# Rounding to FP4 levels by adding large constants, and a product released by the scales

## The edit

Before, the level came from seven comparisons in eight passes over the data: two `tensor_scalar` passes, with constants alone, and six `scalar_tensor_tensor` passes, which read a second tensor. After, a value is rounded to halves, wholes or twos by adding 1.5 x 2^22, 1.5 x 2^23 or 1.5 x 2^24 and taking the constant off again. The part up to 2 is rounded to halves, the part between 2 and 4 to wholes, the part above 4 to twos, and the three are summed: four `tensor_scalar` passes and two `scalar_tensor_tensor` passes. The levels are then in whole units, so GpSimd multiplies the signs by the scale itself and not by half of it; the pass that halved the scales is gone, and GpSimd's product waits for the scales. The reciprocals of the scales are multiplied by 1 - 2^-24, with a drain before and behind, so that ties go down as in the reference.

```diff
+HALVES, WHOLES, PAIRS_OF = 1.5 * 2 ** 22, 1.5 * 2 ** 23, 1.5 * 2 ** 24
+BELOW_ONE = 1.0 - 2.0 ** -24
-def fp4_levels(nc, dve, x, xabs, nb, b, halved, absed):
+def fp4_levels(nc, dve, x, xabs, nb, b, scale_out, absed):
...
     nc.vector.tensor_reduce(bm, x, AX.X, ALU.max, apply_absolute_value=True)
     dve.drain()
-    nc.vector.tensor_scalar(sc, bm, 1.0 / 6.0, 1e-12, ALU.mult, ALU.max)
+    nc.vector.tensor_scalar(sc, bm, 1.0 / 6.0, 1e-12, ALU.mult, ALU.max).then_inc(scale_out, 1)
     dve.drain()
-    nc.vector.tensor_scalar(hs, sc, 0.5, None, ALU.mult).then_inc(halved, 1)
     nc.vector.reciprocal(rc, sc)
+    dve.drain()
+
+    nc.vector.tensor_scalar(rc, rc, BELOW_ONE, None, ALU.mult)
     dve.drain()
     absed()
     nc.vector.tensor_tensor(out=ab, in0=xabs, in1=bcast(rc, FB), op=ALU.mult)
     dve.drain()
 
-    nc.vector.tensor_scalar(lev, ab, 5.0, 2.0, ALU.is_gt, ALU.mult)
-    nc.vector.tensor_scalar(up, ab, 1.75, None, ALU.is_gt)
-    for mid in (3.5, 2.5):
-        dve.drain()
-        nc.vector.scalar_tensor_tensor(out=lev, in0=ab, scalar=mid, in1=lev, op0=ALU.is_gt, op1=ALU.add)
+    nc.vector.tensor_scalar(up, ab, 2.0, 4.0, ALU.max, ALU.min)
+    nc.vector.tensor_scalar(lev, ab, 2.0, HALVES, ALU.min, ALU.add)
     dve.drain()
-    nc.vector.scalar_tensor_tensor(out=lev, in0=lev, scalar=2.0, in1=up, op0=ALU.mult, op1=ALU.add)
-    for mid in (1.25, 0.75, 0.25):
-        dve.drain()
-        nc.vector.scalar_tensor_tensor(out=lev, in0=ab, scalar=mid, in1=lev, op0=ALU.is_gt, op1=ALU.add)
+    nc.vector.tensor_scalar(up, up, WHOLES, WHOLES, ALU.add, ALU.subtract)
+    nc.vector.tensor_scalar(ab, ab, 4.0, PAIRS_OF, ALU.max, ALU.add)
+    dve.drain()
+    nc.vector.scalar_tensor_tensor(out=lev, in0=lev, scalar=HALVES, in1=up, op0=ALU.subtract, op1=ALU.add)
+    dve.drain()
+    nc.vector.scalar_tensor_tensor(out=lev, in0=ab, scalar=PAIRS_OF + 6.0, in1=lev, op0=ALU.subtract, op1=ALU.add)
     dve.drain()
...
                         pool.wait_ge(sign, upto(d))
                         pool.wait_ge(hv, upto(d))
-                        nc.gpsimd.tensor_tensor(out=t[:, :, :], in0=t[:, :, :], in1=bcast(buf["hs"][:, 0:nb], FB),
+                        nc.gpsimd.tensor_tensor(out=t[:, :, :], in0=t[:, :, :], in1=bcast(buf["sc"][:, 0:nb], FB),
                                                 op=ALU.mult).then_inc(out, 1)
```

More of the change, by code:

```diff
@@ L752, in full_attention_pass @@
         s_ps, e_sb, pv_done = k.sem("s_ps"), k.sem("e_sb"), k.sem("pv_done")
-        halved, signed = k.sem("halved"), k.sem("signed")
+        scale_out, signed = k.sem("scale_out"), k.sem("signed")
         o_sb, o_tp, o_out = k.sem("o_sb"), k.sem("o_tp"), k.sem("o_out")
@@ L892, in _ @@
                     split(n, qt)
-            pool.wait_ge(halved, 1)
-            nc.gpsimd.tensor_tensor(out=fp4.sg[:, :, :], in0=fp4.sg[:, :, :], in1=bcast(fp4.buf["hs"][:, :], FB),
+            pool.wait_ge(scale_out, 1)
+            nc.gpsimd.tensor_tensor(out=fp4.sg[:, :, :], in0=fp4.sg[:, :, :], in1=bcast(fp4.buf["sc"][:, :], FB),
                                     op=ALU.mult).then_inc(signed, 1)
@@ L1066, in round_weights @@
             def round_weights():
-                fp4_levels(nc, dve, fp4.ws[:, :, :], fp4.ax[:, :, :], fp4.n, fp4.buf, halved, lambda: None)
+                fp4_levels(nc, dve, fp4.ws[:, :, :], fp4.ax[:, :, :], fp4.n, fp4.buf, scale_out, lambda: None)
                 dve.wait_ge(signed, 1)
@@ L1160, in rounding @@
         self.buf = {n: k.sb("w_" + n, [P, self.n, FB]) for n in ("ab", "lev", "up")}
-        self.buf.update({n: k.sb("w_" + n, [P, self.n]) for n in ("bm", "sc", "rc", "hs")})
+        self.buf.update({n: k.sb("w_" + n, [P, self.n]) for n in ("bm", "sc", "rc")})
         self.moves = [(self.ws[0:m, o + j * nbx:o + (j + 1) * nbx, :].rearrange("p a b -> p (a b)"), src[j * P:j * P + m, :])
@@ L1165, in rounding @@
         self.moves.append((self.ws[:, 6 * nbx:, :].rearrange("p a b -> p (a b)"), a["L0_ffn_w_down"]))
-def fp4_levels(nc, dve, x, xabs, nb, b, halved, absed):
+HALVES, WHOLES, PAIRS_OF = 1.5 * 2 ** 22, 1.5 * 2 ** 23, 1.5 * 2 ** 24
+BELOW_ONE = 1.0 - 2.0 ** -24
+def fp4_levels(nc, dve, x, xabs, nb, b, scale_out, absed):
     ab, lev, up = b["ab"][:, 0:nb, :], b["lev"][:, 0:nb, :], b["up"][:, 0:nb, :]
-    bm, sc, rc, hs = (b[n][:, 0:nb] for n in ("bm", "sc", "rc", "hs"))
+    bm, sc, rc = (b[n][:, 0:nb] for n in ("bm", "sc", "rc"))
     nc.vector.tensor_reduce(bm, x, AX.X, ALU.max, apply_absolute_value=True)
     dve.drain()
-    nc.vector.tensor_scalar(sc, bm, 1.0 / 6.0, 1e-12, ALU.mult, ALU.max)
+    nc.vector.tensor_scalar(sc, bm, 1.0 / 6.0, 1e-12, ALU.mult, ALU.max).then_inc(scale_out, 1)
     dve.drain()
-    nc.vector.tensor_scalar(hs, sc, 0.5, None, ALU.mult).then_inc(halved, 1)
     nc.vector.reciprocal(rc, sc)
+    dve.drain()
+    nc.vector.tensor_scalar(rc, rc, BELOW_ONE, None, ALU.mult)
     dve.drain()
@@ L1208, in fp4_pass @@
                "up": k.sb("up", [P, CH * NBH, FB])}
-        for n in ("bm", "sc", "rc", "hs"):
+        for n in ("bm", "sc", "rc"):
             buf[n] = k.sb(n, [P, CH * NBH])
@@ L1231, in fp4_pass @@
         momented, rooted = k.sem("momented"), k.sem("rooted")
-        halved_x, signs_x, signed_x, xq_sb = (k.sem(n) for n in ("halved_x", "signs_x", "signed_x", "xq_sb"))
-        halved_h, signs_h, signed_h, hq_sb = (k.sem(n) for n in ("halved_h", "signs_h", "signed_h", "hq_sb"))
+        scale_out_x, signs_x, signed_x, xq_sb = (k.sem(n) for n in ("scale_out_x", "signs_x", "signed_x", "xq_sb"))
+        scale_out_h, signs_h, signed_h, hq_sb = (k.sem(n) for n in ("scale_out_h", "signs_h", "signed_h", "hq_sb"))
         x_ps, x_T = k.sem("x_ps"), k.sem("x_T")
@@ L1383, in step @@
             def step(c, p):
-                for sign, hv, out, t, d, nb in ((signs_x, halved_x, signed_x, sgx, c, CH * NBX),
-                                                (signs_h, halved_h, signed_h, sg, c - 1, CH * NBH)):
+                for sign, hv, out, t, d, nb in ((signs_x, scale_out_x, signed_x, sgx, c, CH * NBX),
+                                                (signs_h, scale_out_h, signed_h, sg, c - 1, CH * NBH)):
                     if has(d, NC):
@@ L1420, in step @@
                     dve.drain()
-                    fp4_levels(nc, dve, blocks(xn[:, :, :]), axx[:, :, :], CH * NBX, buf, halved_x,
+                    fp4_levels(nc, dve, blocks(xn[:, :, :]), axx[:, :, :], CH * NBX, buf, scale_out_x,
                                lambda: dve.wait_ge(absed_x, upto(c)))
@@ L1436, in step @@
                     dve.drain()
-                    fp4_levels(nc, dve, blocks(h[:, :, :]), ax[:, :, :], CH * NBH, buf, halved_h,
+                    fp4_levels(nc, dve, blocks(h[:, :, :]), ax[:, :, :], CH * NBH, buf, scale_out_h,
                                lambda: dve.wait_ge(absed_h, upto(c - 1)))
```

## What the kernel has to compute

```python
def fp4_quant_dequant(x):
    xb = x.reshape(shape[:-1] + (shape[-1] // BLOCK, BLOCK))       # BLOCK = 16
    scale = jnp.max(jnp.abs(xb), axis=-1, keepdims=True) / 6.0
    scale = jnp.maximum(scale, jnp.float32(1e-12))
    xn = xb / scale
    idx = jnp.searchsorted(_MID, jnp.abs(xn))    # [0.25, 0.75, 1.25, 1.75, 2.5, 3.5, 5.0]
    q = _GRID[idx] * jnp.sign(xn) * scale        # [0, 0.5, 1, 1.5, 2, 3, 4, 6]
    return q.reshape(shape)

def fp4_linear(x, w):
    return jnp.einsum('bsk,nk->bsn', fp4_quant_dequant(x), fp4_quant_dequant(w))

gate = fp4_linear(x, w_gate)                     # 128 -> 352
y = fp4_linear(x, w_up)
return fp4_linear(jax.nn.silu(gate) * y, w_down) # 352 -> 128
```

## Where the time went without the edit

| | before |
|---|---|
| median of 3 executions | 1992.35 us |
| lowest, highest | 1992.13, 2115.37 us |
| the profiled execution | 1992.04 us |
| its span, slowest core (core 4) | 1990.2 us |
| spans of the eight cores | 1979.7 to 1990.2 us |
| busy PE, DVE, ACT, POOL | 83%, 73%, 72%, 29% |
| mean granted clock of that core | 0.918 |

### Profiler output for the unedited kernel

One profiled execution on the slowest core, in us unless ns is written; L12 is line 12 of the kernel. 1 busy time (PEld: TensorE's weight loads), 2 busy tenths in 40 slices (PEclk: granted clock), 3 DMA queues, 4 the chain that ended last, 5 costly groups with the idle time before them and its releaser, 6 DMA issues. The chain is left out here.

```text
span 1990.2 us, 51972 instructions; the slowest of 8 cores (1979.7 to 1990.2 us)
## 1 busy us (share of the span) xinstructions
PE 1650.1 (83%) x21213; PEld 966.2 (49%) x21213; DVE 1457.4 (73%) x2218; ACT 1427.2 (72%) x2672; POOL 577.7 (29%) x937
## 2 busy tenths in 40 slices
PE   4279999999999995345899659955899999999996
PEld 2012222222222223233788547743577777777775
DVE  6489999999999947985454435534787887878872
ACT  2059999999999994222566427753699998989985
POOL 3001001001110000110000130004778777777771
PEclk9579999999999996577999879987999999999997
DMA  3200000001000002002100230001010101010000
GB/s 97 68 4 2 2 8 28 2 1 34 2 1 2 1 1 44 0 0 73 25 3 3 50 66 2 2 20 56 2 36 23 37 13 48 23 36 24 2 3 8
DMA packets 57981, 42.50 MB, mean 21 GB/s; under 512 B 26420, under 2 KB 53496, under 8 KB 56976
## 3 DMA queue, kind: packets, MB, share of 16 engines
q1 hardware_dynamic: 57476, 38.38, 7.2%
q10 hardware_dynamic: 268, 0.79, 0.1%
HBM read 34.01 MB, written 5.05 MB: 20 GB/s over the span
## 5 line engine op out<-in xcount | busy, mean ns | idle before, releaser
L1050 DVE TENSOR_REDUCE fa_mxb<-fa_pM 128x2 f32<-128x1024 f32 x512 | 593.3, 1217 | 40.2 <-PE fa_pM L929 39.6
L1038 ACT ACTIVATE fa_pexp<-fa_pS 128x512 f32<-128x512 f32 x1024 | 542.0, 597 | 31.5 <-PE fa_pS L967 17.5
L979 PE MATMUL fa_pO<-fa_pexp,A_vst 128*32 128x256 f32 x4096 | 331.7, 392 | 8.0 <-ACT fa_oS L1029 5.8
L929 PE MATMUL fa_pM<-A_kst,A_qst 51*128 51x512 bf16 x1024 | 266.3, 397 | 50.3 <-DMA A_kst<-k_parts 32.5
L967 PE MATMUL fa_pS<-A_qst,A_kst 51*128 51x512 bf16 x1024 | 285.4, 387 | 2.7 <-ACT A_qst L1017 1.8
L967 PEld LDWEIGHTS fa_pS<-A_qst,A_kst 51*128 51x128 bf16 x1024 | 71.8, 93 | 233.4 <-ACT fa_pexp L1038 190.8
L2315 POOL TENSOR_TENSOR D_qc<-D_qc,D_qs 128x256 f32<-128x256 f32 x256 | 177.8, 727 | 2.6 <-DVE D_ss L2217 2.5
L875 POOL CAST fa_mpart<-fa_mx 128x4 bf16<-128x4 f32 x64 | 12.4, 194 | 549.5 <-DVE fa_mx L1054 549.5
L979 PEld LDWEIGHTS fa_pO<-fa_pexp,A_vst 128*32 128x32 f32 x4096 | 84.6, 108 | 177.9 <-issue 111.3
L1942 PE MATMUL D_pj<-D_wqk,D_xs 128*128 128x512 f32 x256 | 139.0, 632 | 4.7 <-DVE D_xs L2204 2.6
L2350 POOL TENSOR_TENSOR D_qn<-D_qc,D_rn 128x512 f32<-128x512 f32 x128 | 129.5, 1043 | 0.2 <-POOL D_qc L2315 0.2
(11 more groups left out here) (295 smaller groups left out, 3318.1 us busy)
## 6 DMA issues: line engine op xcount, KB each, us to landing
D_wqk<-L_ffn_Wqkv SPq DMA_DIRECT2D x6, 1024.0 KB, 5.2
D_wv<-L_ffn_Wqkv SPq DMA_DIRECT2D x6, 512.0 KB, 5.8
D_wo<-L_ffn_Wo SPq DMA_DIRECT2D x6, 512.0 KB, 4.1
D_w<-L_ffn_W SPq DMA_DIRECT2D x6, 341.0 KB
A_qst<-q_parts SPq DMA_DIRECT2D x28, 64.0 KB
A_kst<-k_parts SPq DMA_DIRECT2D x14, 128.0 KB
q_parts<-sp_parts SPq DMA_DIRECT2D x4, 384.0 KB, 2.8
k_parts<-sp_parts SPq DMA_DIRECT2D x12, 128.0 KB, 2.7
```

What stands on the lines that cost most here:

```text
L929: last = nc.tensor.matmul(pair_bank(i)[:, r, :], qst[rows, gi % 2, jj, q0:q0 + P], kst[rows, gi % 2, jj, kb * 512:(kb + 1) * 512], start=T ...
L979: last = nc.tensor.matmul(pO[32 * j:32 * j + 32, cols], vst[:, n // NQ % 2, kt, j, :], pe_[:, kt % 2, j, cols], start=(kt == 0 and half == ...
L1038: nc.scalar.activation(pe_[:, kt % 2, j, :], score_bank(place["scores", n, kt, j]), ACT.Exp, scale=float(HD0) ** -0.5).then_inc(e_sb, 1)
L1050: nc.vector.tensor_reduce(mxb[:, qt, 2 * jj:2 * jj + 2, kb], pair_bank(i), AX.X, ALU.max).then_inc(max_sb, 1)
```

## A guess before measuring

VectorE was taken to bound the feed-forward, its passes almost without a gap. Hidden values 20 us plus inputs 4.5, less 1.2 and 0.5, gave 23 us saved: 1969 us, range 1962 to 1976.

## Measured

The kernel now needs 1.3% less time.

| | before | after |
|---|---|---|
| median | 1992.24 us | 1966.03 us |
| ratio, 95% interval | | 0.9866 [0.9854, 0.9878] |
| profiled execution, its slowest core | 1992.04, 1990.2 us (core 4) | 1966.16, 1964.4 us (core 3) |
| spans of the eight cores | 1979.7 to 1990.2 us | 1952.8 to 1964.4 us |
| feed-forward stage, mean of the cores | 155.5 us | 129.6 us |

A forecast was written before the change was run, and what follows sets the result against it.

The forecast's parts named there:

- The price of the passes: VectorE, hidden call of 1,408 elements: 0.89 us a pass with constants, 1.66 with a second tensor; new six about 6.9 us.
- The hidden values: Four feed-forward rounding calls on 1,408 elements per partition: 11.9 us down to about 6.9, 5.0 less each, 20 us.
- the small costs: Scaling of the reciprocals net of the halving, 1.2 us in eight calls, and 0.5 us subtracted besides; GpSimd wait 0 to 2.
- The weights: One rounding call on 1,120 elements: its 4 us give nothing, since VectorE then waits 11.39 us for TensorE.
- The inputs: Four calls on 512 elements, 2.2 us less each; two count, 4.5 us; the last turns into a wait, third half a microsecond.
- The release of the product: Hidden calls: ScalarE's signs, not the scales, release GpSimd's 2.59 us product; VectorE's wait beside it, about 2 us, stays.
- The way to the other side: Constant passes hold out worse against GpSimd, low clock reaches into the next stage: 23 us and 5 more eaten, 1997 us.

## Looking back

### Why the prediction was right, and which term was too small

**Main cause.** The kernel became 26.2 us faster (1992.24 to 1966.03 us) because VectorE, which bounds the feed-forward stage, does the rounding in six passes for eight, and only two of the six read a second tensor, where six of the eight did. The stage shrank from 155.5 to 129.6 us. With the comparison passes put back alone, everything else of the change kept, it took 155.7 us again. Of the gain, 15.6 us come from the kind of the passes and 10.3 from their number, with all else in the change: with the same six passes made to read a second tensor each, for inputs and hidden values, the stage took 145.2 us.

**The price of the passes** was read off right. The prediction took 0.89 us for a pass with constants and 1.66 for one with a tensor at 1,408 elements; both kept their price (0.89 and 1.63 us), though the operations in them are others. The six passes of a hidden call last 6.87 us, forecast as 6.9. The Trainium skill, "VectorE: DVE Perf Modes", the perf-mode tier table, states that `tensor_scalar` on fp32 in SBUF runs at 2x and `tensor_tensor` at 1x, since the second read port is taken by the second tensor. The traces agree: 0.89 us for a `tensor_scalar` pass against 1.62 to 1.63 for a `tensor_tensor` pass. The `scalar_tensor_tensor` passes take 1.62 to 1.63 too, even where their second tensor is one broadcast column.

**The hidden values** were to give 5.0 us in each of four calls, 20 us, less the small costs. With the old passes put back for the hidden values alone the stage grew by 20.3 us: 19.5 us in the four calls and 0.8 in the waits between them. The path was right: next to none of this term turned into a wait.

**The weights** were to give nothing, and did. Their call became 4.1 us shorter, the wait for TensorE behind it grew from 11.39 to 15.51 us, and the time ahead of the stage stayed at 754 to 760 us.

**The inputs** are the term that was too small. The prediction counted two of the four calls at 2.2 us, 4.5 us in all. It granted the third half a microsecond, which its sum does not hold, and the fourth nothing, since VectorE already waited for TensorE there. With the old passes put back for the inputs alone the stage grew by 6.5 us. In the mean of the eight cores this is made up as follows (an input call is taken from its maxima to its product with the signs):

| part of the stage, us | comparisons back for inputs | changed | difference |
|---|---|---|---|
| first and second input call | 17.22 | 12.76 | 4.46 |
| from there to the hidden maxima of the third chunk's step, with the third input call in it | 35.85 | 33.60 | 2.25 |
| fourth input call and the waits behind it, up to the hidden maxima | 10.44 | 10.22 | 0.22 |
| the rest | 72.56 | 72.98 | -0.42 |

The first two calls gave what was forecast, and so did the fourth within 0.2 us: its waits for TensorE's up projection grew from 0.15 to 2.00 us. The stretch with the third call gave 2.25 us, as much as the call became shorter (2.23). That call was followed by a new wait, as forecast (0 to 0.93 us), but the step that failed is that TensorE's work was taken as fixed. On seven cores the first chunk's last wait for the up projection, which stands ahead of the third call, fell from 1.7 to 1.8 us to 0.7 to 1.2. On core 0 that wait stayed at 1.61 us, and in the third chunk's step TensorE's chain from the first transpose to the end of the last up projection took 11.6 us, where it took 12.2 to 12.7 on the others. The stretch is nearly as long either way: 33.8 us on core 0, 33.6 on each of the others. How much either place would give alone is not shown. A whole step on the slowest cores is no measure of it: the fourth chunk's, from the first gate product to the hidden maxima, fell from 12.83 to 12.18 us there, by 0.65, but by 0.2 in the mean of all cores.

**The small costs** were put at 1.2 us for the scaling net of the halving, and at 0.5 for waits beside GpSimd that move: 1.7 us in all. With the comparisons back everywhere and only the early release, the lost halving and the scaling kept, the stage is 0.3 us longer than before the change. This term was too large by 1.4 us and the inputs' too small by 2.0; both errors go the same way, and make up most of the 3 us between the 23 that were forecast and the 25.9 of the stage.

**The clock in the first chunk's step.** On those seven cores TensorE's matmuls started ahead of that wait at the higher of the two clock levels. Before (core 4), TensorE had been idle for 5.22 us, and a pair of up projections, on 352 columns, takes 1.54 us and the next pairs 1.38; the granted clock from 784.70 to 786.20 us was 0.50, which is 1.2 GHz:

```profile
784.72 1.54 PE L1288 MATMUL fp_pu<-fp_wu,fp_xqT 128*128 128x352 f32 x2 [5.22 <-DVE fp_h L1409]
786.05 1.38 PE L1284 MATMUL fp_pg<-fp_wg,fp_xqT 128*128 128x352 f32 x2
```

After (core 3), the idle time in front of the same pair is 2.30 us, most of the difference because VectorE comes back 2.15 us sooner, and the granted clock from 775.40 to 776.20 us was 1.00, which is 2.4 GHz:

```profile
775.46 0.86 PE L1293 MATMUL fp_pu<-fp_wu,fp_xqT 128*128 128x352 f32 x2 [2.30 <-DVE fp_h L1414]
776.15 1.15 PE L1289 MATMUL fp_pg<-fp_wg,fp_xqT 128*128 128x352 f32 x2
```

Before, and with the comparisons back for the inputs alone, this pair took 1.54 us on all eight cores; after, it took 0.86 on seven and 1.54 on core 0, whose wait stayed at 1.61 us. The idle time in front of the pair was 5.2 to 5.6 us before, 4.5 to 5.6 with those comparisons back, and 2.2 to 3.7 after, but it does not settle the clock by itself: on core 0 it was 2.80 us. It is shown that the clock, the price of the pair and VectorE's wait go together here; the clock was not changed by itself in any run, and why core 0 stayed low is open.

**The scaling of the reciprocals** by itself, with no halving pass in exchange: without it the stage was 1.1 us shorter. The eight calls were 2.6 us shorter, and 1.5 of that turned into waits for TensorE. The short pass shows 0.79 to 2.54 us where it meets GpSimd's product, and that time is not its price: without it the multiplication behind it took 1.30 us for 0.69.

**The release of the product** was to matter little, and with the release put behind the scaling the stage took 129.6 us again. VectorE's pass and GpSimd's product take turns. In the input calls the wait moved from the scaling pass (0.79 to 0.18 us) to the first constant pass (0.43 to 1.12 us). The Trainium skill, "SBUF — State Buffer", section "SBUF: two separate sides", states that the two engines share a port pair as an exclusive lock, and that whichever starts first keeps it for its whole instruction. The traces agree, on both sides: GpSimd's product of 2.59 us took 3.71 when a VectorE multiplication had started 0.36 us ahead of it.

**The way to the other side**, waits beside GpSimd that grow and a low clock that reaches further, did not come: the granted clock of the stage rose from 0.64 to 0.69 on the slowest cores (0.63 to 0.64 before and 0.66 to 0.70 after on the eight), and the stages behind it took 1065 to 1080 us, for 1067 to 1078.

### What to carry to other kernels

On an engine that bounds a stage, count passes by kind: a pass over fp32 whose operands beside the data are constants costs 0.89 us where one with a second tensor costs 1.63, so a formula that needs four of the first and two of the second beats one with two and six by 5 us a call (1,408 elements per partition). When such an engine gets faster, look for the engine that it will then wait for, and do not take that engine's work as fixed: here the same pair of matmuls cost 1.54 or 0.86 us by the clock it was granted, and a saving that was written off as a wait came back in full. A short instruction that looks dear beside another engine's work is often only the one that stands first in the queue: ask where the wait goes when it is gone.

### What the runs showed of the hardware

- A short VectorE pass waited for GpSimd as a long one did: a scaling of 88 elements per partition, 0.21 us by itself, took 2.54 us beside GpSimd's product of 1,408 elements. The multiplication of two tensors, the constant passes and, in the kernel with six tensor passes, the pass with a broadcast column all waited in the same way (four calls of that pass have a mean of 2.74 us, the others of 1.62).
- Which of VectorE's passes waited did not change the stage: 129.6 us in the mean with the wait on a constant pass in the input calls, and 129.6 with it on the scaling.
- The cores of one run fall into two groups in the stage of the changed kernel (128.9 to 129.1 and 130.2 to 130.7 us), and do not part at one place. Core 3 loses its time in the last down projections: a group of three transposes takes 0.85 us at the lower clock there, where on core 4 the one at the same place takes 0.61 and the next 0.49. Cores 0 and 5 lose part of it in the fourth chunk's waits for the up projection: 2.5 and 3.0 us, for 1.6 to 1.9 on the others.
